# Two batches' normalisation moved into the pairs of the batches before them, and a maximum over partitions taken by TensorE

## The chip, the cores and the metric

One core of a Trainium2 chip runs the whole program. The metric is the device time of one execution in microseconds (us); three runs are shown, and the profiled execution is a fourth. TensorE (PE) multiplies, with weight loads (PEld) overlapped; VectorE (DVE), ScalarE (ACT) and GpSimd (POOL) do the elementwise work; SyncE (SP) issues most transfers.

## The reference

The input x is 4 x 512 tokens of width 128. The program computes a mixture of experts, an attention and the same mixture again, each on a layer norm of x and added to x:

```python
x = x + 0.5 * ffn(layernorm(x))      # 8 experts, top 1, capacity 320, 128 -> 512 -> 128
x = x + attn(layernorm(x))           # 16 heads of 64, causal; tanh on q, k, v and on the output
x = x + 0.5 * ffn(layernorm(x))

q, k, v = (tanh(s @ W + b) split into heads ...)
alpha = softmax(where(causal, q k^T / 8, min));  ctx = alpha v;  out = tanh(ctx @ Wo + bo)
```

## The kernel before

Every engine has its own instruction list, written out by hand in Python; the order on an engine is the order of the code, and semaphores (`wait_ge`, `then_inc`) tie the engines together. There are three stages: `experts(0)` with its routing, the attention, `experts(1)`.

The attention goes over 4 batches `b` and, in each, over 8 pairs `r` of heads. It is pipelined over pairs: every engine has a function `step(b, r)`, and in one step TensorE projects k and q of pair i (`kq`, L839), computes the scores of pair i-1 (L869), the context of pair i-2 for one head (`context`, L901 to L903), v of pair i (L849), the transposes of the context of pair i-3 (`context_t`, L655) and the context of the second head. ScalarE does the tanh (L569, L571, L577), the high half of v (L583), the exponentials (L591). Products are made exact by splitting a float32 operand into two float16 halves: VectorE casts the exponentials to their high half (`p_high`, L1371, three chunks a pair) and subtracts for the low half of two chunks (`p_low`, L1376); GpSimd subtracts for the first chunk's low half and for v's (`p_low`, `v_low`, both through L414). VectorE also normalises the context (`normalise`, L1381, L1385). In pair 3 of batches 1 to 3 the previous batch's output projection runs (`project_out`, L918), in pair 4 it is turned back and added, and statistics are taken for the second mixture (`add_and_measure`); in pairs 5 and 6 VectorE normalises it (`norm_batch`), and pair 6 or 7 transposes it (`turn_batch`).

Ahead of its projections the input of a batch must be normalised and split. That is done by five pieces of four tiles each: `x_stats` (VectorE: statistics, L1037 to L1044), `inv_std` (GpSimd: a power, L375), `x_apply` (VectorE: scale and apply into the tile `xa`, L1052 to L1060), `norm_x` and `split_x` (TensorE: four transposes into the bank `tT`, L655; ScalarE: high half, L532), `x_low` (VectorE: low half, L1360). For batch 0 they stand ahead of the attention. For batches 1, 2 and 3 the dictionaries of L67 say in which pair of batch 0 they run; they stand at the head of VectorE's step, before its casts:

```python
X_STATS, X_APPLY, X_TURN = {1: 1, 3: 2, 5: 3}, {2: 1, 4: 2, 6: 3}, {3: 1, 5: 2, 7: 3}
```

The attention's weights are scaled by a power of two taken from the largest magnitude among them. In `experts(0)` VectorE reduces along the rows (`largest`, L1326 to L1334), GpSimd takes the maximum over the partitions and hands it to all (`partition_all_reduce`, L410), and VectorE makes the scales (`scale_weights`, L1272 to L1277) and splits the weights between the experts.

Of the kernel before, what the change touches and what calls it, by code (L numbers as in the profile page):

```python
# [29 lines left out]
F32 = mybir.dt.float32  # L30
# [3 lines left out]
ALU = mybir.AluOpType  # L34
ACT = mybir.ActivationFunctionType
X_AXIS = mybir.AxisListType.X
ABSMAX = bass.bass_isa.ReduceOp.max

P = 128
NTOK = 2048  # L40
# [23 lines left out]
SCORES_IN = (2, 5, 6)  # L64


X_STATS, X_APPLY, X_TURN = {1: 1, 3: 2, 5: 3}, {2: 1, 4: 2, 6: 3}, {3: 1, 5: 2, 7: 3}  # L67
LATE, SPLITS = 5, 6
SHADOW = NPAIR - 1 - GT

# [20 lines left out]
def macaron(nc, x_d, wq, bq, wk, bk, wv, bv, wo, bo, gate_w, w1, b1, w2, b2, out):  # L91
    ctx = ExitStack()
    with ctx:
# [6 lines left out]
        def sem(name):  # L100
# [80 lines left out]

        am = sb("am", [P, 8], F32)
        amc = sb("amc", [P, 4], F32)
        Tq = [sb(f"Tq{u}", [P, GN], F32) for u in range(2)]
        Tk = [sb(f"Tk{u}", [P, GN], F32) for u in range(2)]
        Vh = [sb(f"Vh{u}", [P, GT, 2, HD + 1], F16) for u in range(2)]
# [32 lines left out]
            logit_ps dl_ready el_ready mask_ready rank_ps rank_read route_step idx_ready scattered  # L219
            w1_in0 w1_in1 w2_in0 w2_in1 xe_ps xe_ready h_ps h_ready y_ps yt_ready back_ps y_ready y_sc0 y_sc1  # L220
            cleared mean_ready centred xn_tile first_ready late_ready here_ready y_hi y_lo late_ps late_added
            xm_ready order_ready spot_ready hot_ready xn_half n_hi n_lo part_in part_ps amax_part passed amax amax_all wscale w_split w_ready
            q_ps k_ps v_ps tq tk tv v_hi v_lo
            s_ps exp_done p_hi p_lo_v p_lo_p ctx_ps rden_ready ctxn ct_ps ct_ready wo_ps yt yt_ps x_added
            x_hi x_lo""".split()
# [115 lines left out]
        def _(pool):  # L341
# [63 lines left out]
            for u in range(2):  # L405
                pool.memset(Vh[u][:, :, :, HD:HD + 1], 1.0)
            pool.iota(first[:], [[1, GN]], base=0, channel_multiplier=0,
                      allow_small_or_imprecise_dtypes=True).then_inc(S["first_ready"], 1)
            pool.wait_ge(S["amax"], 1)
            pool.partition_all_reduce(am[:, 1:2], am[:, 0:1], P, ABSMAX).then_inc(S["amax_all"], 1)  # L410
            experts(0)

            def low(dst, src, hi, done):
# [10 lines left out]
            def step(b, r, score=True, between=None, behind=None):  # L424
# [7 lines left out]
                if behind:  # L432
                    behind()

            def batch_inv_std(b):
                inv_std(NS + NG + b, 0, GT)

            def batch_dispatch(b):
                dispatch(NS + b, 1, GT * b, GT)
# [6 lines left out]
                                        X[:, at, :], None).then_inc(S["scattered"], 16)  # L446

            for r in range(NPAIR):
                step(0, r, score=r > 0, between=(lambda: inv_std(NS + X_STATS[r], 0, GT)) if r in X_STATS else None)
            pool.wait_ge(S["slots_empty"], 32)  # L450
            for r in range(NPAIR):
                step(1, r, between=(lambda: batch_inv_std(0)) if r == 4 else None)

            for b in range(2, NG):
                for r in range(NPAIR):
                    step(b, r, between=(lambda: batch_inv_std(b - 1)) if r == 4 else None,
                         behind=(lambda: dispatch_tile(b - 2, r - SHADOW - 1)) if r > SHADOW else None)
            step(NG, 0)
            batch_inv_std(NG - 1)
# [9 lines left out]
        def _(act):  # L469
# [144 lines left out]
                    copy_ct(i - 3, (r - 3) % NPAIR)  # L614

            for r in range(NPAIR):
                step(0, r, score=r > 0, turn=r > 2, between=(lambda: split_x(X_TURN[r])) if r in X_TURN else None)
            for b in range(1, NG):
                def shadow():
                    if b > 1:  # L620
                        exp_logits(NS + b - 2, 0, GT)
                    out_tanh(b - 1, tT)

                turn = 6 if b == NG - 1 else 7
                between = {SHADOW: shadow, turn: lambda: copy_xt(NG - 1 + b, 0, tT)}
                if b == NG - 1:
                    between[7] = lambda: exp_logits(NS - 1 + b, 0, GT)
                for r in range(NPAIR):
                    step(b, r, between=between.get(r))
            step(NG, 0, project=False)  # L630
# [11 lines left out]
        def _(pe):  # L642
# [49 lines left out]
            def experts(phase):  # L692
                n0, loads = E * phase, E // 2 * phase

                def gather(e, groups):
                    for g in groups:
                        gather_group(phase, e, g)

                def tokens(e):
                    pe.wait_ge(S["xm_ready"], (E - 2) * phase + e - 1)  # L700
                    pe.wait_ge(S["xe_ready"], n0 + e)
                    for j in range(2):
                        last = nc.tensor.transpose(tT[:, P * j:P * j + P], XM[e % 2][:, j, :], identf[:])
# [26 lines left out]
                def turn_back(e):  # L730

                    pe.wait_ge(S["yt_ready"], n0 + e + 1)
                    if n0 + e:
                        pe.wait_ge(S["y_ready"], n0 + e)
                    at = range(MAIN, 2 * CAP, P) if e % 2 else range(0, MAIN, P)
                    for j, o in enumerate(at):
                        last = nc.tensor.transpose(cx[:, P * j:P * j + P], YT[e // 2 % 2][:, o:o + P], identf[:])
                    last.then_inc(S["back_ps"], 1)

                if phase:  # L740
                    gather(0, (NG - 1,))
                    gather(1, (NG - 1,))
                    hidden(0)
                    hidden(1)
                    outputs(0)
                    outputs(1, lambda: tokens(2))
                    tokens(3)
                else:
                    gather(0, range(NG))
                    gather(1, (0,))  # L750
                    hidden(0)
                    gather(1, range(1, NG))
                    outputs(0)
# [214 lines left out]

            pe.wait_ge(S["w_split"], SPLITS)
            for r in range(NPAIR):  # L970
                turned = r in X_TURN
                step(0, r, score=r > 0, mix=r > 1, turn=r > 2, early=(lambda: norm_x(X_TURN[r])) if turned else None,
                     tt_read=(S["x_lo"], X_TURN[r - 1 + r % 2] + 1) if r > 2 else None)
            for b in range(1, NG):
                def shadow():
                    project_out(b - 1, tT)
                    if b > 1:
                        rank_batch(b - 2, cx)

                turn = 6 if b == NG - 1 else 7  # L980
                early = {SHADOW: shadow, 4: lambda: turn_out(b - 1), turn: lambda: turn_batch(b - 1)}
                tt_read = {SHADOW: (S["yt"], b + 1),
                           4: (S["x_added"], b),
                           turn: (S["xt_ready"], NG + b)}
                route, cx_read = {}, {}
                if b > 1:
                    route[SHADOW], cx_read[SHADOW] = lambda: route_logits(b - 2, cx), (S["rank_read"], NS + b - 1)
                if b == NG - 1:
                    route[7], cx_read[7] = lambda: route_logits(b - 1, cx), (S["dl_ready"], NS + b)
                for r in range(NPAIR):  # L990
                    step(b, r, early=early.get(r), route=route.get(r), cx_read=cx_read.get(r), tt_read=tt_read.get(r))
# [37 lines left out]
        def _(dve):  # L1029
# [115 lines left out]
            def experts(phase, between=None):  # L1145
# [95 lines left out]
                else:  # L1241
# [98 lines left out]
            def x_stats(g):  # L1340

                dve.wait_ge(gsem[g], 16)
                if g == 0:
# [68 lines left out]
            def norm_batch(n, g, halves=(0, 1)):  # L1412
                half_tiles = GT // 2
                if 0 in halves:
                    ln_scale(NS + NG - 1 + n, GT * g, 0, GT)
                for h in halves:
                    t = GT * g + half_tiles * h
                    ln_apply(XN[:, t:t + half_tiles], t, half_tiles, S["xn_half"])

            for r in range(NPAIR):  # L1420
                def between():
                    if r in X_STATS:
                        x_stats(X_STATS[r])
                    if r in X_TURN:
                        x_low(X_TURN[r])
                    if r in X_APPLY:
                        x_apply(X_APPLY[r])

                step(0, r, score=r > 0, mix=r > 1, between=between)
# [71 lines left out]
```

## Time and profile before

| what | value |
|---|---|
| runs | 440.94 us median of 3 (439.9 to 441.31) |
| the profiled execution | 440.64 us, its span 438.9 us, mean granted TensorE clock 0.978 |
| TensorE busy | 393.9 us, 90% of the span |
| VectorE busy | 316.8 us, 72% |
| ScalarE busy | 253.2 us, 58% |
| GpSimd busy | 205.5 us, 47% |

The span is from the first to the last instruction of the core; the execution's own time holds 1.7 us more. Busy shares are means over stages with different limits. A matmul's record overlaps the next one's, so TensorE busy all through a stretch doesn't by itself say that it sets the pace.

### The profile page before, as it was taken

How to read it: one execution, taken by the hardware profiler on the slowest of the kernel's cores; microseconds unless marked ns; L12 is line 12 of the kernel's file. 1: busy time of each engine (PE TensorE's matmuls, PEld its weight loads, DVE VectorE, ACT ScalarE, POOL GpSimd, SP SyncE). 2: the span in 40 equal slices, each digit the busy share in tenths (PEclk: the TensorE clock that was granted, in tenths of full speed). 3: DMA queues.
4: the chain of work that ended last, by engine and by line, in shares of the span. 5: the costliest groups of instructions: out<-in, count | busy, mean ns of one | idle time of the engine just before them, and what ended most of it. 6: DMA issues, size and time to landing. Idle time of an engine off the chain costs nothing.

```text
span 438.9 us, 11248 instructions
## 1 busy us (share of the span) xinstructions
PE 393.9 (90%) x4535; PEld 298.5 (68%) x4535; DVE 316.8 (72%) x843; ACT 253.2 (58%) x399; POOL 205.5 (47%) x173
## 2 busy tenths in 40 slices
PE   1889999577988999998999998999998979789992
PEld 1847677346877887687787686888586866557671
DVE  7787777529999977299878499877589887554321
ACT  5802555065876786477887477778386760235450
POOL 5474255247445453254353266655157560341556
PEclk9999999898999999999999999999999998989997
DMA  8943742136000000000000000000000010116621
GB/s 251 374 188 96 216 125 77 33 98 219 3 1 1 2 4 1 1 25 3 1 2 4 1 25 14 9 8 2 1 25 9 15 38 1 36 45 190 185 91 38
DMA packets 26252, 27.03 MB, mean 62 GB/s; under 512 B 2768, under 2 KB 21663, under 8 KB 25928
## 3 DMA queue, kind: packets, MB, share of 16 engines
q1 hardware_dynamic: 23766, 22.02, 16.0%
q0 software_dynamic: 2304, 4.25, 3.0%
q8 instruction: 36, 0.59, 0.6%
q14 instruction: 16, 0.13, 0.1%
q10 hardware_dynamic: 130, 0.04, 0.0%
HBM read 18.30 MB, written 9.58 MB: 64 GB/s over the span
## 4 chain that ended last, share of the span: by engine, by line
PE 65%; DVE 21%; issue 8%; ACT 2%; POOL 2%; DMA 1%; POOLq 0%; DVEq 0%; ACTq 0%
PE sc L869 8%; DVE Pl L1376 8%; DVE Ph L1371 7%; PE sc L715 7%; PE pj L724 6%; PE pj L839 6%; PE tT L918 5%; PE cx L901 4%; PE cx L903 3%; PE cx L902 3%; PE pj L849 3%; PE tT L655 3%; PE pj L869 2%; PE pj L918 2%; PE sc L648 2%
## 5 line engine op out<-in xcount | busy, mean ns | idle before, releaser
L869 PE MATMUL sc<-Tq,Tk 64*128 64x128 f32 (+2 forms) x640 | 78.6, 345 | 0.0
L901 PE MATMUL cx<-Vh,Ph 128*128 128x65 f16 x630 | 65.7, 197 | 12.3 <-DVE Pl L1376 7.9
L901 PEld LDWEIGHTS cx<-Vh,Ph 128*128 128x128 f16 x630 | 58.3, 98 | 18.5 <-POOL Vl L414 7.6
L869 PEld LDWEIGHTS sc<-Tq,Tk 64*128 64x128 f32 x640 | 62.3, 187 | 11.6
L902 PE MATMUL cx<-Vl,Ph 128*128 128x64 f16 x630 | 65.5, 195 | 0.0
L903 PE MATMUL cx<-Vh,Pl 128*128 128x65 f16 x630 | 65.2, 195 | 0.0
L1371 DVE CAST Ph<-Pf 128x1024 f16<-128x1024 f32 (+1 forms) x48 | 49.6, 1036 | 14.6 <-ACT Pf L591 14.4
L902 PEld LDWEIGHTS cx<-Vl,Ph 128*128 128x128 f16 x630 | 58.7, 100 | 0.5 <-issue 0.3
L903 PEld LDWEIGHTS cx<-Vh,Pl 128*128 128x128 f16 x630 | 58.8, 99 | 0.0
L504 ACT ACTIVATE hT<-sc,RT 128x320 f32<-128x320 f32 x64 | 33.7, 527 | 30.6 <-PE sc L715 30.0
L1371 DVE CAST Ph<-Wf 128x1024 f16<-128x1024 f32 (+1 forms) x48 | 43.9, 915 | 6.6 <-ACT Wf L591 6.6
L414 POOL TENSOR_TENSOR Vl<-Tv,Vh 128x512 f16<-128x512 f32 x16 | 20.2, 1263 | 59.7 <-ACT Vh L583 59.7
L414 POOL TENSOR_TENSOR Pl<-Wf,Ph 128x1024 f16<-128x1024 f32 x16 | 34.8, 2177 | 20.9 <-DVE Ph L1371 20.9
L414 POOL TENSOR_TENSOR Pl<-Pf,Ph 128x1024 f16<-128x1024 f32 x16 | 35.0, 2185 | 16.6 <-DVE Ph L1371 16.5
L591 ACT ACTIVATE Wf<-sc,pshift 128x1024 f32<-128x1024 f32 x32 | 35.6, 1113 | 9.9 <-PE sc L869 7.2
L591 ACT ACTIVATE Pf<-sc,pshift 128x1024 f32<-128x1024 f32 x32 | 35.5, 1113 | 7.8 <-PE sc L869 5.3
L869 PE MATMUL pj<-Tq,Tk 64*128 64x128 f32 x256 | 38.8, 272 | 0.0
L569 ACT ACTIVATE Tk<-pj,am 128x512 f32<-128x512 f32 x32 | 22.0, 687 | 28.8 <-PE pj L839 28.8
L715 PE MATMUL sc<-xeT,W 128*128 128x320 f32 x128 | 37.2, 435 | 1.5 <-issue 0.8
L414 POOL TENSOR_TENSOR Vl<-Wf,Vh 128x512 f16<-128x512 f32 x16 | 21.9, 1371 | 33.0 <-ACT Vh L583 32.9
L1376 DVE TENSOR_TENSOR Pl<-Wf,Ph 128x1024 f16<-128x1024 f32 (+1 forms) x32 | 36.5, 1140 | 0.5
L724 PE MATMUL pj<-hT,W 128*128 128x320 f32 x128 | 36.8, 433 | 0.0
(247 smaller groups left out, 991.5 us busy)
## 6 DMA issues: line engine op xcount, KB each, us to landing
W<-in_L_ffn_w SPq DMA_DIRECT2D x32, 256.0 KB, 3.1
disp<-empty SPq DMA_DIRECT2D x2, 1320.0 KB, 7.7
XE<-disp SPq DMA_DIRECT2D x18, 132.0 KB, 2.4
X<-xmid SPq DMA_DIRECT2D x4, 256.0 KB, 3.5
out<-X SPq DMA_DIRECT2D x4, 256.0 KB, 2.3
XR<-disp SPq DMA_DIRECT2D x18, 33.0 KB, 2.2
X<-in_L_attn_states SPq DMA_DIRECT2D x2, 256.0 KB, 3.3
X<-in_L_attn_states SPq DMA_DIRECT2D x1, 512.0 KB, 4.9
```

The lines of the kernel that those rows point to most:

```text
L414: pool.tensor_tensor(dst, src, hi, ALU.subtract).then_inc(done, 1)
L504: act.activation(hT[e % 2][:, ft, :], hbank[ft][:, 0:CAP], ACT.Relu, bias=RT[:, B1_COL + k:B1_COL + k + 1]).then_inc(S["h_ready"], 1)
L591: act.activation(Pf[u][:, :, at], source, ACT.Exp, scale=0.125, bias=pshift[:]).then_inc(S["exp_done"], 1)
L715: mm(hbank[ft][:, 0:CAP], W1[e % 2][:, P * ft:P * ft + P], xeT[e % 2][:], start=True, stop=True).then_inc(S["h_ps"], 1)
L724: last = mm((pj0, pj1)[e % 2][:, 0:CAP], W2[e % 2][:, ft, :], hT[e % 2][:, ft, :], start=ft == 0, stop=ft == FT - 1)
L869: m = mm(score_bank(h, c)[:, o + x:o + y], Tk[u][half(h), q:q + P], Tq[u][half(h), q + x:q + y], start=False, stop=last and (c, h) != (2, 0))
L901: mm(bank[:, o:o + HD + 1], Ph[u][:, h, a:a + P], Vh[u][:, kt, h, :], start=kt == 0, stop=False)
L902: mm(bank[:, o:o + HD], Ph[u][:, h, a:a + P], Vl[u][:, kt, h, :], start=False, stop=False)
L903: last = mm(bank[:, o:o + HD + 1], Pl[u][:, h, a:a + P], Vh[u][:, kt, h, :], start=False, stop=kt == qt)
L918: last = mm(ps[:], Wf[:, 3072 + P * r:3072 + P * r + P], CT[:, r, :], start=r == 0, stop=r == NPAIR - 1)
L1371: dve.tensor_copy(Ph[u][:, :, at], Pf[u][:, :, at]).then_inc(S["p_hi"], 1)
L1376: dve.tensor_tensor(Pl[u][:, :, at], Pf[u][:, :, at], Ph[u][:, :, at], ALU.subtract).then_inc(S["p_lo_v"], 1)
```

## The change

Three things change. First, the five pieces for batch 1 are spread over pairs 1, 3 and 5 of batch 0; those for batch 2 move to pairs 0, 1 and 2 of batch 1, those for batch 3 to pairs 0, 1 and 2 of batch 2. The keys of the dictionaries become (batch, pair), and the order of the norms' semaphore counts follows (`X_NORM`, `B_NORM`). Within a VectorE step the order statistics, low, apply becomes statistics, apply, low. Second, the maximum over partitions leaves GpSimd: TensorE transposes the column of maxima into one row, VectorE reduces the row to one value, TensorE multiplies a row of ones by it, which puts it on all partitions, and the scaling reads it from there. Third, waits follow: TensorE's `turn_back(0)` waits for the scaling's first step, and the wait for `x_low` ahead of `context_t` stands only in pairs that turn a batch.

```diff
-X_STATS, X_APPLY, X_TURN = {1: 1, 3: 2, 5: 3}, {2: 1, 4: 2, 6: 3}, {3: 1, 5: 2, 7: 3}
+X_STATS, X_APPLY, X_TURN = {(0, 1): 1, (1, 0): 2, (2, 0): 3}, {(0, 3): 1, (1, 1): 2, (2, 1): 3}, {(0, 5): 1, (1, 2): 2, (2, 2): 3}
+
+X_NORM, B_NORM = (NS, NS + 1, NS + 2, NS + 4), (NS + 3, NS + 5, NS + 6, NS + 7)
...
@@ gpsimd
-            pool.wait_ge(S["amax"], 1)
-            pool.partition_all_reduce(am[:, 1:2], am[:, 0:1], P, ABSMAX).then_inc(S["amax_all"], 1)
...
+            def x_inv_std(g):
+                inv_std(X_NORM[g], 0, GT)
...
-                step(0, r, score=r > 0, between=(lambda: inv_std(NS + X_STATS[r], 0, GT)) if r in X_STATS else None)
+                step(0, r, score=r > 0, between=(lambda: x_inv_std(X_STATS[0, r])) if (0, r) in X_STATS else None)
...
-                step(1, r, between=(lambda: batch_inv_std(0)) if r == 4 else None)
+                step(1, r, between=(lambda: batch_inv_std(0)) if r == 4 else (lambda: x_inv_std(2)) if r == 0 else None)
...
-                    step(b, r, between=(lambda: batch_inv_std(b - 1)) if r == 4 else None,
+                    early = (lambda: x_inv_std(X_STATS[b, r])) if (b, r) in X_STATS else None
+                    step(b, r, between=(lambda: batch_inv_std(b - 1)) if r == 4 else early,
@@ scalar
+                if b < NG - 1:
+                    between[2] = lambda: split_x(X_TURN[b, 2])
@@ tensor, in experts
+                def turn_max():
+
+                    pe.wait_ge(S["amax"], 1)
+                    nc.tensor.transpose(tT[0:1, TOP:TOP + P], am[:, 0:1], identf[:]).then_inc(S["amax_row"], 1)
+
+                def spread_max():
+                    pe.wait_ge(S["onesf_set"], 1)
+                    pe.wait_ge(S["amax_one"], 1)
+                    mm(cx[:, TOP:TOP + 1], onesf[:], am[0:1, 1:2], start=True, stop=True).then_inc(S["amax_all"], 1)
...
                     if n0 + e:
                         pe.wait_ge(S["y_ready"], n0 + e)
+                    else:
+                        pe.wait_ge(S["wscale"], 1)
...
                     outputs(0)
+                    turn_max()
                     hidden(1)
+                    spread_max()
                     tokens(2)
@@ tensor, the attention
-                step(0, r, score=r > 0, mix=r > 1, turn=r > 2, early=(lambda: norm_x(X_TURN[r])) if turned else None,
-                     tt_read=(S["x_lo"], X_TURN[r - 1 + r % 2] + 1) if r > 2 else None)
+                step(0, r, score=r > 0, mix=r > 1, turn=r > 2, early=(lambda: norm_x(X_TURN[0, r])) if turned else None,
+                     tt_read=(S["x_lo"], X_TURN[0, r] + 1) if turned else None)
...
+                if b < NG - 1:
+                    early[2] = lambda: norm_x(X_TURN[b, 2])
+                    tt_read[2] = (S["x_lo"], X_TURN[b, 2] + 1)
@@ vector, in experts
                 gathered(1)
+                if not phase:
+                    dve.wait_ge(S["amax_row"], 1)
+                    dve.tensor_reduce(am[0:1, 1:2], tT[0:1, TOP:TOP + P], X_AXIS, ALU.max).then_inc(S["amax_one"], 1)
                 normalise_rows(2)
...
-                s.done(dve.tensor_scalar(am[:, 2:3], am[:, 1:2], 1e-30, None, ALU.max))
+                s.done(dve.tensor_scalar(am[:, 2:3], cx[:, TOP:TOP + 1], 1e-30, None, ALU.max))
@@ vector, the attention
+            def norm_next(b, r):
+
+                if (b, r) in X_STATS:
+                    x_stats(X_STATS[b, r])
+                if (b, r) in X_APPLY:
+                    x_apply(X_APPLY[b, r])
+                if (b, r) in X_TURN:
+                    x_low(X_TURN[b, r])
...
-                    step(b, r, between=between.get(r))
+                    step(b, r, between=between.get(r, lambda: norm_next(b, r)))
```

## Rows read from the trace of the kernel before

**Rows 1.** Busy time by stretch, one pair each: PE, PEld, DVE, ACT, POOL; clock.

```profile
109.37:117.04 7.67, 7.67 (x129) 6.40 (x126) 7.49 (x22) 6.32 (x9) 4.08 (x4) 1.00 0.01 2
117.04:125.77 8.73, 7.40 (x125) 5.93 (x122) 8.45 (x17) 5.83 (x8) 3.33 (x3) 1.00 0.01 2
125.77:133.88 8.11, 7.78 (x129) 6.38 (x125) 7.86 (x22) 6.32 (x9) 4.90 (x4) 1.00 0.01 2
133.88:142.40 8.52, 7.40 (x124) 5.93 (x121) 8.24 (x17) 5.83 (x8) 3.50 (x3) 1.00 0.01 2
142.40:150.01 7.61, 7.61 (x129) 6.44 (x125) 6.98 (x11) 6.30 (x9) 4.32 (x3) 1.00 0.01 3
...
185.78:193.38 7.60, 7.60 (x128) 6.42 (x125) 6.88 (x22) 5.83 (x9) 3.59 (x3) 1.00 0.13 37
193.38:201.20 7.82, 7.35 (x124) 5.93 (x121) 7.33 (x14) 5.86 (x9) 4.25 (x3) 1.00 0.01 2
201.20:209.10 7.90, 7.23 (x125) 5.99 (x121) 7.48 (x12) 5.82 (x8) 3.99 (x3) 1.00 0.01 2
209.10:216.70 7.60, 7.60 (x128) 6.43 (x125) 5.78 (x10) 6.31 (x10) 3.44 (x3) 1.00 0.01 2
216.70:223.87 7.17, 7.17 (x124) 5.97 (x121) 5.57 (x10) 5.83 (x9) 3.56 (x2) 1.00 0.01 3
...
329.30:338.41 9.11, 7.40 (x124) 5.93 (x121) 8.63 (x16) 5.85 (x9) 6.03 (x4) 1.00 0.03 9
```

**Rows 2.** The chain of waits, 128 to 146 us: start, length, what.

```profile
139.35 0.85 DVE xa L1060 x3
...
142.57 1.30 PE pj L839 x6
```

**Rows 3.** VectorE's timeline, pairs 0/3 and 0/4: start, length, instruction.

```profile
112.82 0.29 DVE L1037 BATCH_NORM_STATS2 st<-X 128x6 f32<-128x128 f32 x1
...
114.22 0.68 DVE L1360 TENSOR_TENSOR XL<-tT,XH 128x512 f16<-128x512 f32 x1
114.83 0.68 DVE L1371 CAST Ph<-Pf 128x1024 f16<-128x1024 f32 x1
...
119.87 1.35 DVE L1371 CAST Ph<-Pf 128x512 f16<-128x512 f32 x1
...
121.86 0.15 DVE L1052 TENSOR_TENSOR ra<-r 128x4 f32<-128x4 f32 x1
...
123.48 0.68 DVE L1371 CAST Ph<-Wf 128x1024 f16<-128x1024 f32 x1
```

**Rows 4.** GpSimd's timeline, `v_low` of three pairs.

```profile
112.64 1.24 POOL L414 TENSOR_TENSOR Vl<-Tv,Vh 128x512 f16<-128x512 f32 x1 [3.04 <-ACT Vh L583]
...
119.82 1.12 POOL L414 TENSOR_TENSOR Vl<-Wf,Vh 128x512 f16<-128x512 f32 x1 [2.10 <-ACT Vh L583]
...
196.17 1.18 POOL L414 TENSOR_TENSOR Vl<-Tv,Vh 128x512 f16<-128x512 f32 x1 [1.23 <-ACT Vh L583]
```

**Rows 5.** VectorE's timeline, pairs 1/3 to 1/5.

```profile
182.80 0.69 DVE L1371 CAST Ph<-Pf 128x1024 f16<-128x1024 f32 x1 [7.83 <-ACT Pf L591]
...
191.04 0.69 DVE L1371 CAST Ph<-Wf 128x1024 f16<-128x1024 f32 x1
...
196.40 1.50 DVE L1376 TENSOR_TENSOR Pl<-Wf,Ph 128x512 f16<-128x512 f32 x1
...
198.92 0.69 DVE L1371 CAST Ph<-Pf 128x1024 f16<-128x1024 f32 x1
```

**Rows 6.** GpSimd's timeline in `experts(0)`: the maximum over partitions.

```profile
45.55 0.38 POOL L410 PARTITION_ALL_REDUCE am<-am  x1 [5.98 <-issue]
```

**Rows 7.** VectorE's timeline in `experts(0)`, around that maximum.

```profile
44.87 0.48 DVE L1176 COPY xeT<-tT 128x320 f32<-128x320 f32 x1
...
45.96 0.15 DVE L1273 TENSOR_SCALAR am<-am 128x1 f32<-128x1 f32 x1 [0.48 <-POOL am L410]
```

**Rows 8.** TensorE's timeline in `experts(0)`: `hidden(2)`.

```profile
45.59 2.39 PE L715 MATMUL sc<-xeT,W 128*128 128x320 f32 x8 [0.79 <-issue]
```

More of the change, by code:

```diff
@@ L36 @@
 X_AXIS = mybir.AxisListType.X
-ABSMAX = bass.bass_isa.ReduceOp.max
 P = 128
@@ L57 @@
 NEG = -30000.0
+TOP = 3 * P
 LN_PSHIFT = float(np.log(16.0))
@@ L183, in macaron @@
         amc = sb("amc", [P, 4], F32)
+        onesf = sb("onesf", [1, P], F32)
         Tq = [sb(f"Tq{u}", [P, GN], F32) for u in range(2)]
@@ L221, in macaron @@
             cleared mean_ready centred xn_tile first_ready late_ready here_ready y_hi y_lo late_ps late_added
-            xm_ready order_ready spot_ready hot_ready xn_half n_hi n_lo part_in part_ps amax_part passed amax amax_all wscale w_split w_ready
+            xm_ready order_ready spot_ready hot_ready xn_half n_hi n_lo part_in part_ps amax_part passed onesf_set amax amax_row amax_one amax_all wscale w_split w_ready
             q_ps k_ps v_ps tq tk tv v_hi v_lo
@@ L433, in step @@
                     behind()
+            def x_inv_std(g):
+                inv_std(X_NORM[g], 0, GT)
             def batch_inv_std(b):
-                inv_std(NS + NG + b, 0, GT)
+                inv_std(B_NORM[b], 0, GT)
             def batch_dispatch(b):
@@ L616, in _ @@
             for r in range(NPAIR):
-                step(0, r, score=r > 0, turn=r > 2, between=(lambda: split_x(X_TURN[r])) if r in X_TURN else None)
+                step(0, r, score=r > 0, turn=r > 2, between=(lambda: split_x(X_TURN[0, r])) if (0, r) in X_TURN else None)
             for b in range(1, NG):
@@ L970, in _ @@
             for r in range(NPAIR):
-                turned = r in X_TURN
-                step(0, r, score=r > 0, mix=r > 1, turn=r > 2, early=(lambda: norm_x(X_TURN[r])) if turned else None,
-                     tt_read=(S["x_lo"], X_TURN[r - 1 + r % 2] + 1) if r > 2 else None)
+                turned = (0, r) in X_TURN
+                step(0, r, score=r > 0, mix=r > 1, turn=r > 2, early=(lambda: norm_x(X_TURN[0, r])) if turned else None,
+                     tt_read=(S["x_lo"], X_TURN[0, r] + 1) if turned else None)
             for b in range(1, NG):
@@ L1280, in _ @@
             dve.memset(carry[:], 0.0).then_inc(S["carry0"], 1)
+            dve.memset(onesf[:], 1.0).then_inc(S["onesf_set"], 1)
             dve.memset(empty[:], 0.0).then_inc(S["cleared"], 1)
@@ L1347, in x_stats @@
                     dve.wait_ge(S["late_added"], 1)
-                ln_stats(NS + g, GT * g, 0, GT)
+                ln_stats(X_NORM[g], GT * g, 0, GT)
             def x_apply(g):
-                ln_scale(NS + g, GT * g, 0, GT)
+                ln_scale(X_NORM[g], GT * g, 0, GT)
                 if g:
@@ L1414, in norm_batch @@
                 if 0 in halves:
-                    ln_scale(NS + NG - 1 + n, GT * g, 0, GT)
+                    ln_scale(B_NORM[n - 1], GT * g, 0, GT)
                 for h in halves:
@@ L1418, in norm_batch @@
                     ln_apply(XN[:, t:t + half_tiles], t, half_tiles, S["xn_half"])
-            for r in range(NPAIR):
[L1421 to L1429, printed above, removed]
+            def norm_next(b, r):
[5 more added lines that the diff above has]
+                    x_low(X_TURN[b, r])
+            for r in range(NPAIR):
+                step(0, r, score=r > 0, mix=r > 1, between=lambda: norm_next(0, r))
             dve.wait_ge(S["carry0"], 2)
             def batch_stats(b):
-                ln_stats(NS + NG + b, GT * b, 0, GT)
+                ln_stats(B_NORM[b], GT * b, 0, GT)
             for b in range(1, NG):
```

## The prediction

> **What bounds the kernel now.** I call pair b/r the pair r of heads in batch b, both counted from 0 as in the code, S the three-step statistics of one batch (`x_stats`), A its scaling and application (`x_apply`), L its low half (`x_low`). I first read the busy time per pair. A pair that nothing delays takes 7.17 us, with TensorE busy all through; the same pair with four more transposes takes 7.60 [rows 1]. The pairs 0/3 to 0/7 take 7.67, 8.73, 8.11, 8.52 and 7.61, together 40.64; VectorE is busy 7.49, 8.45, 7.86, 8.24 and 6.98 of them, against 5.57 in the plain pair [rows 1]. Three of the five hold a `norm_x`, so TensorE alone would need 5 x 7.17 + 3 x 0.43 = 37.14; 3.50 us are VectorE's. The chain of waits says the same: it runs through VectorE (139.35, the application of batch 3's rows) and goes over to TensorE's projection at 142.57, where the extra work ends [rows 2]. So the stretch from 109 to 142 us is VectorE's, the plain pairs of batches 1 to 3 are TensorE's.
>
> VectorE's timeline of pairs 0/3 and 0/4 gives the prices [rows 3]: S from 112.82 to 114.22 is 1.40, L to the first cast at 114.83 is 0.61, A from 121.86 to 123.48 is 1.62. One batch costs 3.63 us; the change removes none of it.
>
> **Batch 0: what goes.** Before, 0/3 holds S+L, 0/4 A, 0/5 S+L, 0/6 A, 0/7 L; after, 0/1 S (as before), 0/3 A and 0/5 L remain. Two `norm_x` leave it, each four transposes, 0.43 on TensorE (7.60 - 7.17).
>
> 0/6 and 0/7 become plain, 7.17 each; 0/5 keeps its transposes, and its L of 0.61 fits in the 7.17 - 5.57 = 1.60 that VectorE has spare in a plain pair, so 7.60. The dispute is 0/3 and 0/4. A now follows the low parts of 0/3, just when GpSimd begins `v_low`. S met that there and was not held: `v_low` began at 112.64, and S still took 1.40 [rows 3, 4]. Others are held: the cast at 119.87 took 1.35 beside the `v_low` of 119.82, the subtraction at 196.40 took 1.50 beside the one of 196.17, and each ended only after its `v_low` had [rows 3 to 5]. A beside `v_low` is in no row. Its first operation has two SBUF inputs, as the held subtraction has, so I take it as held: about 1.1 (the `v_low` of 119.82 took 1.12 [rows 4]) + 1.62 = 2.7 where 2.01 stood. Against that, A is gone from 0/2, but the second normalisation of that step waits for a context that ends at 109.37, where 0/3 begins [rows 1], so only part of its 1.62 arrives; I estimate 0.4 to 0.5 of the 3.45 from there to S at 112.82. So 0/3 is not shortened: 7.9, the length of pair 1/6 [rows 1], in which the low parts come late too; and 0/4, which has no extra left but starts behind, the same 7.9. Sum: 7.9 + 7.9 + 7.60 + 7.17 + 7.17 = 37.74, a gain of 2.90.
>
> Bounds: if A is not held, 0/3 is 7.17 and 0/4 about 7.67 (half a microsecond of late low parts), sum 36.78, gain 3.86; with no lag at all 36.28, gain 4.36. If the lag stays through 0/4 and 0/5 at 8.52 and 8.11 as now, 38.87, gain 1.77.
>
> The Trainium skill (SBUF — State Buffer, "Who interferes with whom") has it that a VectorE instruction with two SBUF inputs, or in a two-port mode, and a GpSimd instruction that reads SBUF exclude each other, and the later one waits to the end. The rows of the held cast and the unheld S agree; by that rule A is held and the gain is the 2.9, without it 3.9.
>
> **Batches 1 and 2: what comes.** Each gets S in pair 0, A in pair 1, L and `norm_x` in pair 2, all plain pairs today. Everything that a step issues: on VectorE 3.63 us; on GpSimd one power operation between `v_low` and `p_low`, with `p_low` queued behind it, for which the second cast on VectorE and TensorE's context wait; on ScalarE one `split_x` between the tanh and `v_high`; on TensorE four transposes, and a wait for L ahead of the context's transposes. No DMA is issued, and the rows of x landed long before, so the waits on them cost nothing.
>
> The nearest sequence is 1/4 to 1/6: an addition and S, half of A, the other half of A. It loses nothing in 1/4's own length, 7.60 with its four transposes [rows 1], but leaves the first cast at 191.04, and the last low part of that step ends at 196.40 + 1.50 = 197.90, 4.52 into pair 1/5 [rows 5]. There the half A (to the first cast at 198.92, 1.1 us) makes 1/5 7.82, 0.65 over plain [rows 1, 5]. My step is the same with S in front and the whole A, 1.62, in place of 1.1: both stand on the chain from the low parts through the first cast to the context's second half, so pair 1/1 is 7.82 + 0.51 = 8.33. Pair 1/0 stays 7.17: S's 1.40 lies within the 1.60 spare. In 1/2 the last low part starts, as in 0/5, just ahead of `v_low`, which `split_x` moves later, and L lies ahead of a cast that waits for its exponentials: 7.60, the transposes alone. From 1/3 on nothing is left, since the output projection there lets VectorE rest (7.83 us ahead of the cast at 182.80 [rows 5]). Together 7.17 + 8.33 + 7.60 = 23.10 against 21.51: +1.59 a batch, +3.18 for both.
>
> Bounds a batch: 0.43 (transposes alone, VectorE's work all hidden) to 1.94 + 0.43 + 0.73 = 3.10. The 1.94 is pair 3/5, which holds a whole A behind late low parts and takes 9.11; the 0.73 is pair 1/6 at 7.90 [rows 1]. I take 1.59 since 1/4's step, like mine, has no indirect DMA on GpSimd and 3/4's has.
>
> **The weights' maximum.** Removed: GpSimd's all-reduce, which starts only at 45.55, 5.98 after its engine went idle, takes 0.38, and for which VectorE waits 0.48 at 45.96 [rows 6, 7]. That wait lies beside TensorE's `hidden(2)`, running from 45.59 [rows 8]; nothing on the path waits for it, so its end gains 0. Added: a transpose and a one-column product on TensorE, a reduction of 128 values on VectorE while it waits for rows of `XE`. The path goes through TensorE: `hidden(2)` waits 0.79 [rows 8] for the copy of 44.87 [rows 7], which waits for the transposes that the two new instructions precede. At 0.11 each (a quarter of 0.43) that is +0.2, and TensorE is busy from there on, so it stays. Neither the one-row reduction nor the one-column product is in a row: from 0 (they slip into the 0.79) to 0.6 (VectorE's reduction waits a round trip). The new wait of `turn_back(0)` for the first scaling step is over at 46.1 by the row of now [rows 7], while `hidden(2)` ahead of it lasts 2.39 from 45.59.
>
> **Sum.** -2.90 + 3.18 + 0.2 = +0.48. The profiled execution took 440.64, so 441.1; the median of the runs is 440.94, 0.30 above it, which makes 441.4. I predict 441.3, which is no change within 0.3% (1.3 us), about what a measurement here can tell.
>
> **Rivals.**
> Faster: VectorE's spare time in batches 1 and 2 hides most. A is not held in 0/3 (gain 3.86) and the whole A costs no more than the half (0.65 + 0.43 a batch, 2.16): -1.5, 439.3. For it: three pairs of 1.60 spare hold 4.8 us, more than 3.63. Against: 1/4 to 1/6 have as much spare and lose 1.38. With that gain it decides where a batch costs under 1.2.
> Slower: the lag of S carries through A as in 3/5. A late low part meets `v_low`, A comes behind it, the first cast comes so late that the context's second half waits: 1.94 + 0.43 = 2.37 a batch, 4.74, less 2.90, plus 0.2: +2.0, 442.9. For it: the row of 3/5. Against: 1/5's 7.82. It decides where a batch costs over 2.0.
> The batch 0 gain is not there: 0/3 to 0/5 stay VectorE's, gain 1.77 with all else as forecast: +1.6, 442.5.
> The maximum's new path costs the full 0.6: +0.4, which alone changes no verdict.
>
> **Chances.** Forecast 0.52, faster rival 0.20, slower rival 0.18, small gain in batch 0 0.10. The forecast's own bounds stay mostly within 1.3 us of the median. Range 439.2 to 443.0: from the faster rival to the slower. Faster 0.20, same 0.52, slower 0.28.
>
> **What would show it.** Pair lengths in the changed profile: 0/3 and 0/4 near 7.9, 0/6 and 0/7 at 7.17; 1/1 and 2/1 near 8.3, 1/0 and 2/0 at 7.17, 1/2 and 2/2 at 7.60; A in 0/3 stretched from 1.62 to about 2.7; `hidden(2)` some 0.2 later. It is wrong if 1/1 is under 7.9 or over 8.9, if A in 0/3 takes 1.62, or if the end of the experts before the attention moves by over 0.6.

## The result and the profile after

The changed kernel takes 438.64 us in the median of 11 runs (436.49 to 439.96); the kernel before, run beside it on the same chip, 440.94. The ratio is 0.9941, its 95% interval 0.9924 to 0.9957: by it 2.6 us faster, where 441.3 and no change were forecast. The profiled execution took 439.94, its span is 438.2.

Busy time by stretch in the changed kernel, one pair each from 0/2 to 1/2 (after the length: PE, PEld, DVE, ACT, POOL; clock), beside the pairs of [rows 1]:

```profile
101.29:108.91 7.62, 6.96 (x114) 5.55 (x115) 6.87 (x8) 5.88 (x8) 4.62 (x3) 1.00 0.49 194
108.91:116.82 7.91, 7.34 (x124) 5.92 (x121) 7.70 (x17) 5.83 (x8) 2.89 (x2) 1.00 0.01 2
116.82:124.92 8.10, 7.23 (x125) 5.99 (x121) 7.17 (x10) 5.82 (x8) 3.94 (x3) 1.00 0.01 2
124.92:132.53 7.61, 7.61 (x129) 6.44 (x126) 5.97 (x11) 6.33 (x10) 3.26 (x2) 1.00 0.01 2
132.53:139.70 7.17, 7.17 (x125) 5.97 (x121) 5.58 (x10) 5.83 (x9) 3.57 (x2) 1.00 0.01 2
...
146.87:154.04 7.17, 7.17 (x125) 5.97 (x121) 6.31 (x21) 5.83 (x9) 3.81 (x3) 1.00 0.01 2
154.04:162.30 8.26, 7.40 (x124) 5.93 (x121) 7.78 (x16) 5.86 (x9) 4.12 (x3) 1.00 0.01 2
162.30:169.91 7.61, 7.61 (x129) 6.44 (x126) 6.97 (x11) 6.30 (x9) 4.32 (x3) 1.00 0.01 3
```

Pair by pair this is the forecast: 7.91 and 8.10 (7.9 and 7.9), 7.61, 7.17; then 7.17, 8.26, 7.61 (7.17, 8.33, 7.60). What was not forecast is the row above them: 0/2 takes 7.62 where 10.45 stood. These two rows can't be compared by themselves: in this execution TensorE is at half clock (1.2 GHz, a granted clock of 0.50) from the start of 0/0 at 89.15 to 96.5, and 0/0 and 0/1 together take 12.14 where 9.52 stood; in the execution of the kernel before it was at half clock in 0/2. The comparison is made below, from a mark on VectorE.

VectorE's timeline in pair 0/3: A behind the low parts, beside the answer to [rows 3].

```profile
111.46 0.69 DVE L1404 TENSOR_TENSOR Pl<-Wf,Ph 128x512 f16<-128x512 f32 x1
112.07 1.08 DVE L1076 TENSOR_TENSOR ra<-r 128x4 f32<-128x4 f32 x1
...
113.58 1.11 DVE L1084 TENSOR_SCALAR xa<-X 128x127 f32<-128x127 f32 x4
114.61 0.69 DVE L1399 CAST Ph<-Pf 128x1024 f16<-128x1024 f32 x1
```

and GpSimd's `v_low` beside it:

```profile
111.69 1.44 POOL L415 TENSOR_TENSOR Vl<-Tv,Vh 128x512 f16<-128x512 f32 x1 [2.83 <-ACT Vh L588]
```

Its first operation takes 1.08, not 0.15, and ends with `v_low`, at 113.13. From 112.07 to the cast at 114.61 it is 2.54, against the 2.7 of the forecast. That is the rule of the Trainium skill (SBUF — State Buffer, "Who interferes with whom") that the prediction weighed, and the trace agrees.

The maximum in the changed kernel, beside [rows 6 to 8]; first VectorE's timeline:

```profile
41.58 0.28 DVE L1278 TENSOR_REDUCE am<-tT 1x1 f32<-1x128 f32 x1 [1.38 <-PE tT L709]
...
44.84 0.48 DVE L1200 COPY xeT<-tT 128x320 f32<-128x320 f32 x1
...
45.37 0.15 DVE L1300 TENSOR_SCALAR am<-cx 128x1 f32<-128x1 f32 x1
```

and TensorE's:

```profile
41.27 0.27 PE L709 MATMUL tT<-identf,am 128*1 128x128 f32 x1
...
43.63 0.38 PE L714 MATMUL cx<-am,onesf 1*128 1x1 f32 x2
...
45.55 2.39 PE L732 MATMUL sc<-xeT,W 128*128 128x320 f32 x8 [1.07 <-issue]
```

`hidden(2)` starts at 45.55 (45.59 before): the transpose of 41.27 and the products of 43.63 have ended before its wait of 1.07 begins. VectorE reads the spread maximum at 45.37 without a wait.

### The profile page after: what moved, and what is told of

Read it like the earlier page. It is cut to its first block, busy times and chain, and to the rows that moved or that the text cites. A ratio compares the mean times of both kernels' runs of the same rounds, so it can differ in the third digit from the quotient of the medians.

```text
span 438.2 us, 11254 instructions
## 1 busy us (share of the span) xinstructions
PE 392.5 (90%) x4538; PEld 297.7 (68%) x4538; DVE 317.0 (72%) x845; ACT 253.4 (58%) x399; POOL 204.9 (47%) x172
## 4 chain that ended last, share of the span: by engine, by line
PE 65%; DVE 20%; issue 7%; ACT 3%; POOL 3%; DMA 2%; SPq 0%; POOLq 0%; DVEq 0%; ACTq 0%
PE sc L890 9%; DVE Pl L1404 8%; PE pj L860 7%; PE sc L732 6%; DVE Ph L1399 5%; PE pj L741 5%; PE tT L939 5%; PE cx L922 4%; PE pj L870 4%; PE cx L924 4%; PE tT L662 4%; PE cx L923 4%; PE pj L890 2%; PE pj L939 2%; PE sc L883 2%
## 5 line engine op out<-in xcount | busy, mean ns | idle before, releaser
L890 PEld LDWEIGHTS sc<-Tq,Tk 64*128 64x128 f32 x640 | 62.3, 187 | 11.6
L415 POOL TENSOR_TENSOR Vl<-Tv,Vh 128x512 f16<-128x512 f32 x16 | 18.9, 1180 | 60.4 <-ACT Vh L588 60.3
L415 POOL TENSOR_TENSOR Pl<-Pf,Ph 128x1024 f16<-128x1024 f32 x16 | 34.1, 2132 | 24.3 <-DVE Ph L1399 24.3
L415 POOL TENSOR_TENSOR Pl<-Wf,Ph 128x1024 f16<-128x1024 f32 x16 | 35.7, 2231 | 13.7 <-DVE Ph L1399 13.7
L1399 DVE CAST Ph<-Wf 128x1024 f16<-128x1024 f32 (+1 forms) x48 | 39.1, 815 | 3.9 <-ACT Wf L596 3.6
L1404 DVE TENSOR_TENSOR Pl<-Wf,Ph 128x1024 f16<-128x1024 f32 (+1 forms) x32 | 39.3, 1228 | 0.5
```

The lines of the kernel that those rows point to most:

```text
L415: pool.tensor_tensor(dst, src, hi, ALU.subtract).then_inc(done, 1)
L890: m = mm(score_bank(h, c)[:, o + x:o + y], Tk[u][half(h), q:q + P], Tq[u][half(h), q + x:q + y], start=False, stop=last and (c, h) != (2, 0))
L1399: dve.tensor_copy(Ph[u][:, :, at], Pf[u][:, :, at]).then_inc(S["p_hi"], 1)
L1404: dve.tensor_tensor(Pl[u][:, :, at], Pf[u][:, :, at], Ph[u][:, :, at], ALU.subtract).then_inc(S["p_lo_v"], 1)
```

## The experiments

Each kernel was timed beside the kernel before on the same chip. The medians come from several chips, on which the kernel before took 440.34 to 441.1, so compare the ratios. Only order and place of work change, except in `no_apply`, which leaves work out, and in `busy_before` and `busy_after`, which add nine products.

| kernel | median, us | ratio to before | S to first low part of 0/2 | S to 1/0 |
|---|---|---|---|---|
| before (profiled) | 440.94 | | 13.19 | 52.58 |
| control | 441.15 | 0.9981 (0.9957 to 1.0005) | 14.42 | 54.79 |
| max_only | 439.71 | 0.9963 (0.9943 to 0.9982) | 14.50 | 54.85 |
| max_again | 439.94 | 0.9982 (0.9957 to 1.0007) | 13.20 | 53.55 |
| busy_before | 441.0 | 1.0005 (0.9983 to 1.0026) | 14.76 | 55.11 |
| no_apply | 437.44 | 0.9939 (0.9919 to 0.9958) | 11.57 | 50.83 |
| move_only | 439.12 | 0.9960 (0.9938 to 0.9982) | 12.21 | 49.20 |
| after (profiled) | 438.64 | 0.9941 (0.9924 to 0.9957) | 13.04 | 50.03 |
| after_again | 439.24 | 0.9952 (0.9929 to 0.9976) | 12.74 | 49.75 |
| busy_after | 438.1 | 0.9945 (0.9924 to 0.9966) | 11.58 | 48.57 |
| apply_in_2 | 438.13 | 0.9948 (0.9925 to 0.9972) | 13.18 | 48.70 |
| apply_in_4 | 437.23 | 0.9939 (0.9915 to 0.9962) | 11.57 | 47.70 |
| shadow | 434.5 | 0.9879 (0.9849 to 0.9909) | 12.84 | 49.83 |
| both | 433.37 | 0.9821 (0.9796 to 0.9845) | 11.58 | 47.71 |

The last two columns come from each profiled execution: from the start of S of batch 1 in pair 0/1 to VectorE's first subtraction in step 0/2, and to the start of pair 1/0. S is the mark because it waits, by the code, for rows of x that the experts write, and starts 7.0 to 8.0 us after the attention does, another time in each execution. A stretch at half clock (1.2 GHz) that overlaps pair 0/0 or 0/1 delays the first low part: 11.6 becomes 12.2 to 13.0, and 13.2 becomes 14.4 to 14.8. Like is compared with like below.

**The change taken apart, and a control.** `control` is the kernel before under another name; `max_only` and `max_again` are one kernel, before with the new maximum; `move_only` has the new places and GpSimd's maximum; `after_again` is the changed kernel.

```diff
 max_only, max_again: before, and of the change only
+                    turn_max() ... spread_max()
-            pool.partition_all_reduce(am[:, 1:2], am[:, 0:1], P, ABSMAX).then_inc(S["amax_all"], 1)
 move_only: before, and of the change only
+X_STATS, X_APPLY, X_TURN = {(0, 1): 1, (1, 0): 2, (2, 0): 3}, {(0, 3): 1, (1, 1): 2, (2, 1): 3}, {(0, 5): 1, (1, 2): 2, (2, 2): 3}
```

> The kernel before, unchanged, timed against itself, so that the granted clock of each of its executions is seen. Theory of the sum (the pair lengths carry the whole change): 440.9, clock about 0.978 in all executions. Theory of the clock (the rest of the gain is in where TensorE is granted half its clock): its executions have a clock of 0.975 to 0.982, below the 0.980 to 0.996 of the changed kernel's.

> Only the maximum over partitions goes through TensorE; all five pieces of the norm stay where they were. Theory of the sum: 0.2 to 0.6 us slower than before, 441.1 to 441.5, at the same clock. Rival, the maximum is the gain: GpSimd's late all-reduce held something that the profile hides, then 1.5 to 2.5 us faster, about 439. Theory of the clock: the added TensorE work does not change the idle stretches, so the clock stays near 0.978 and the time within 0.6 of before.

> Only the norms of batches 2 and 3 move; the maximum stays on GpSimd. Theory of the sum: pairs 0/3 to 0/7 shorter by 2.7, pairs 0 to 2 of batches 1 and 2 longer by 1.3 to 1.6 each, so 0.3 to 0.5 faster or no change, 440.5 to 441. Theory of the clock: TensorE no longer waits for VectorE in batch 0, the half-clock stretch at 105 us goes, the mean clock rises to 0.985 or more, and the time is 438 to 439. If the maximum is the gain: within 0.5 of before.

> The changed kernel again, on the same chip as the other three: 438.6 by its earlier runs, clock 0.980 to 0.996, with executions of a higher clock faster: 0.010 of the mean clock was worth about 2 us among the earlier ones (438.2 at 0.980, 436.1 at 0.988, 434.8 at 0.996). By the theory of the sum the time does not go with the clock.

> The maximum over partitions alone, a second time. If its 1.2 us are a gain of its own: 439.7 again, with a mean clock near 0.987. If they came from where the half-clock stretches fell in twelve executions: 440.5 to 441.3, clock near 0.981.

The control's interval holds 1, and the gain comes again: 0.9952. The move alone gives 0.9960, 1.8 us of it, and not by a higher clock: the median granted clock of its executions is 0.977, the control's 0.981. The maximum alone gives 0.9963 once and 0.9982 once, its second interval reaching over 1. So the move carries most, and the maximum shows no cost; its gain is small and not settled by these two.

**A in 0/2 left out.** `no_apply` is the kernel before with the scaling and application of batch 1 not done at all (its rows are never normalised); only the semaphores are counted.

```diff
             def x_apply(g):
+                if g == 1:
+                    dve.sem_inc(S["scale_step"], 3)
+                    dve.sem_inc(S["xa_ready"], GT)
+                    return
```

> The kernel before with one step left out: in pair 0/2 VectorE does not scale and apply the rows of batch 1 (1.62 us of its work); batch 1 then reads the rows that stand in the tile. As forecast (that step is hidden by TensorE, whose context of 0/2 ends when it ends): 0.2 to 0.5 us faster. Rival, the step is paid in full and more, since in most executions TensorE is at half clock in pairs 0/0 and 0/1 and at full clock in 0/2, so that VectorE is the late one there and its low parts then meet GpSimd's subtraction: 1.6 to 2.6 faster, pair 0/3 near 7.9 in place of 9.08, pairs 0/0 to 0/3 near 27.5 in place of 29.6.

0.9939 is 2.7 us, as much as the whole change, and above the 0.2 to 0.5 of the forecast's own step. VectorE's timeline of `max_again` (the order of before) and of `busy_after` (the changed order), neither with half clock between the rows, shows why. First `max_again`:

```profile
96.31 0.29 DVE L1050 BATCH_NORM_STATS2 st<-X 128x6 f32<-128x128 f32 x1 [6.45 <-issue]
...
102.56 1.50 DVE L1393 TENSOR_TENSOR Pl<-Pf,Ph 128x512 f16<-128x512 f32 x1
103.98 0.15 DVE L1065 TENSOR_TENSOR ra<-r 128x4 f32<-128x4 f32 x1
...
105.59 0.68 DVE L1388 CAST Ph<-Wf 128x1024 f16<-128x1024 f32 x1
...
106.74 2.30 DVE L1388 CAST Ph<-Wf 128x1024 f16<-128x1024 f32 x1
...
109.50 1.22 DVE L1393 TENSOR_TENSOR Pl<-Wf,Ph 128x1024 f16<-128x1024 f32 x1
...
111.09 1.65 DVE L1393 TENSOR_TENSOR Pl<-Wf,Ph 128x512 f16<-128x512 f32 x1
```

Then `busy_after`:

```profile
96.26 0.29 DVE L1062 BATCH_NORM_STATS2 st<-X 128x6 f32<-128x128 f32 x1 [7.05 <-issue]
...
102.51 1.49 DVE L1405 TENSOR_TENSOR Pl<-Pf,Ph 128x512 f16<-128x512 f32 x1
103.92 0.68 DVE L1400 CAST Ph<-Wf 128x1024 f16<-128x1024 f32 x1
105.24 0.18 DVE L1410 RECIPROCAL rden<-cx 128x4 f32<-128x4 f32 x1 [0.64 <-PE cx L925]
...
105.80 1.57 DVE L1400 CAST Ph<-Wf 128x1024 f16<-128x1024 f32 x1
...
107.83 1.22 DVE L1405 TENSOR_TENSOR Pl<-Wf,Ph 128x1024 f16<-128x1024 f32 x1
...
109.42 0.69 DVE L1405 TENSOR_TENSOR Pl<-Wf,Ph 128x512 f16<-128x512 f32 x1
```

GpSimd's `p_low` of that step, in `max_again`:

```profile
106.35 2.14 POOL L413 TENSOR_TENSOR Pl<-Wf,Ph 128x1024 f16<-128x1024 f32 x1 [2.84 <-DVE Ph L1388]
```

and in `busy_after`:

```profile
104.68 2.14 POOL L415 TENSOR_TENSOR Pl<-Wf,Ph 128x1024 f16<-128x1024 f32 x1 [1.23 <-DVE Ph L1400]
```

From S to the first low part of 0/2 it is 13.19 with A and 11.57 without: 1.62, all of A. A stands ahead of the first cast, and `p_low` waits for that cast. The second cast ends 0.55 after `p_low` in both (at 109.04 and 107.37), and the low part follows it. Without A, VectorE does wait for TensorE's context, 0.64 ahead of 105.24; but the second cast behind it is held by the same `p_low` to 107.37, so this wait costs nothing. `no_apply` has the same 0.64 and the same 11.57. VectorE, with the GpSimd subtractions that hold it, sets the pace there. With A there is a further price: the last low part is held by `v_low` and takes 1.65, not 0.69.

**Is it the clock ahead of the attention?** In both kernels TensorE's stretches at half clock fall elsewhere in each execution. Nine products of no use were put where TensorE waits for the first normalised rows.

```diff
+            keep_busy(9, sc[0])
             pe.wait_ge(S["var_ready"], NS + 1)
```

> The kernel before with nine dummy products on TensorE in the 2.4 us that it idles ahead of the attention. If the half-clock stretch at 85 to 97 us comes from that idle time and costs the later pairs: the stretch goes, pairs 0/0 to 0/2 start as in the first profile (0/0 in 3.14), time 1 to 2 us less, 439 to 440. If the stretch does not depend on it or costs nothing: 441, within 0.5 of before.

> The changed kernel with the same nine products. If the change's gain over the forecast is due to the half-clock stretch ahead of VectorE's work, it shrinks here: the changed kernel falls by less than the other, 438 to 439, and the difference between the two kernels is 0.5 to 1.5 us. If the move is worth the same at any clock, the difference stays at 2 to 2.4 us.

1.0005 and 0.9945: the change gains 0.6% with the products as without. By itself that doesn't settle the question, since the products didn't remove the stretch: the profile of `busy_before` still has 6.8 us of it at 89.3. The executions with no half clock from S to 1/0 settle it: 53.55 in `max_again`, 48.57 in `busy_after`, 4.98 less at full clock. So the gain is not that stretch's.

**A elsewhere.**

```diff
-{(0, 3): 1, (1, 1): 2, (2, 1): 3}
+{(0, 2): 1, (1, 1): 2, (2, 1): 3}     apply_in_2
+{(0, 4): 1, (1, 1): 2, (2, 1): 3}     apply_in_4
```

> The changed kernel with the scaling and application A of batch 1 put back into pair 0/2; statistics stay in 0/1, the low half in 0/5, batches 2 and 3 and the maximum stay as changed. My corrected theory: at full clock A lengthens 0/2 only from 8.72 to about 9.0 (the 8.72 of busy_after against the 9.01 of max_again), and what made it cost 1.7 in the kernel before was the S and L that met the late low parts in 0/3; those are gone, so 0/3 takes 7.2 to 7.6 in place of 7.92, 0/4 7.17 to 7.6 in place of 8.10, and pairs 0/3 to 0/7 sum to 36.3 to 37.2 against 37.95: the time is 0.5 to 1.3 us under the changed kernel, some 437.5 to 438.5 where the kernel before takes 440.7. Rival: A costs 1.7 in 0/2 whatever follows it; then 0/0 to 1/0 takes 56.20 + 1.7 less the 0.8 to 1.6 that 0/3 and 0/4 lose without A, 56.3 to 57.1, and the time is the changed kernel's 439 or up to 1 us above it. The forecast's own step: 0/2 holds at 10.45 for the context even at full clock.

> The changed kernel with A of batch 1 moved one pair later, to 0/4. Corrected theory: 0/2 stays at 8.7 at full clock, 0/3 holds no extra work and takes 7.2 to 7.5, its low parts end in time, and A at the head of 0/4 fills the 1.60 that VectorE has spare there: 0/4 7.2 to 7.7, 0/5 7.6 to 7.8. Pairs 0/3 to 0/7 sum to 36.4 to 37.3 against 37.95, A takes about 1.6 as nothing of GpSimd lies under it: 0.6 to 1.5 us under the changed kernel. Rival: the 0.75 and 0.93 that pairs 0/3 and 0/4 have over plain come from the short fill of the pipeline (late low parts out of 0/2) and not from A; then 0/3 and 0/4 stay together at 15.5 to 16.0 and the time is the changed kernel's.

`apply_in_2` is not faster than the changed kernel (1/0 comes 48.70 after S, 48.57 in `busy_after`): the rival has it, A costs its 1.6 in 0/2, and its absence from 0/3 gives as much back. So what the change gained in 0/2 was not gained by leaving that place; the work that follows it in 0/3, S and L, had to go too. In `apply_in_4` 0/3 is plain, 7.17, and 1/0 comes 0.87 earlier than in `busy_after`; that is in the expected range, though A was held again. In the time it doesn't show: 0.9939 against the changed kernel's 0.9941. VectorE's timeline of `apply_in_4`:

```profile
109.13 0.69 DVE L1404 TENSOR_TENSOR Pl<-Wf,Ph 128x512 f16<-128x512 f32 x1
110.77 0.69 DVE L1399 CAST Ph<-Pf 128x1024 f16<-128x1024 f32 x1 [0.95 <-ACT Pf L596]
...
116.89 1.08 DVE L1076 TENSOR_TENSOR ra<-r 128x4 f32<-128x4 f32 x1
```

The idle 0.95 is new: VectorE has caught up, and waits for the exponentials.

**Work moved to where VectorE rests.** In pair 3 of batches 1 to 3 VectorE rests 7.83 us [rows 5]. `shadow` puts S and A of batches 2 and 3 there, GpSimd's power ahead of its `v_low`, and the transposes, the split and L into pair 5; `both` has A of batch 1 in 0/4 as well.

```diff
-{(0, 1): 1, (1, 0): 2, (2, 0): 3}, {(0, 3): 1, (1, 1): 2, (2, 1): 3}, {(0, 5): 1, (1, 2): 2, (2, 2): 3}
+{(0, 1): 1, (1, 3): 2, (2, 3): 3}, {(0, 3): 1, (1, 3): 2, (2, 3): 3}, {(0, 5): 1, (1, 5): 2, (2, 5): 3}
...
+                if b and (b, r) in X_STATS:
+                    x_inv_std(X_STATS[b, r])
                 if score:
                     v_low(i - 1, 1 - u)
```

> The changed kernel with statistics and application of batches 2 and 3 in pair 3 of batches 1 and 2, where VectorE rests 7.8 us while TensorE makes the output projection, GpSimd's power ahead of its low half of v there, and the four transposes with split and low half in pair 5. Corrected theory: pairs 0 to 2 of batches 1 and 2 go back from 23.05 to 21.51, pair 3 stays as it is, and 1/5 and 2/5 grow by the transposes and the low half, 0.4 to 1.1 each; together -0.8 to -2.2 us, the time 436.5 to 438.3 where the kernel before takes 440.7. Rival: VectorE's pair 5 already holds half an application and is late (7.82), so the low half carries its lag into pairs 6 and 7 and batches 1 and 2 lose 1.5 or more there: no gain or slower than the changed kernel.

> The two edits together: A of batch 1 in pair 0/4, and statistics and application of batches 2 and 3 in pair 3 of batches 1 and 2 with their low half in pair 5. If the gains lie in different stretches, as the corrected theory has it, they add: 0/0 to 1/0 as in apply_in_4 (55.3 with no half-clock stretch in it), pairs 0 to 2 of batches 1 and 2 at 21.51 and pairs 3 to 7 of them as in shadow (45.10 and 46.21); the time is 0.4 to 1.2 us under shadow's, 433.3 to 434.3 where the kernel before takes 440.4. Rival: the earlier end of batch 0 makes transfers or GpSimd's work late further on, and the time is shadow's 434.5 or above.

0.9879 and 0.9821: each is faster than the changed kernel and the one before, with intervals that don't meet the changed kernel's. VectorE's timeline of `shadow` in pair 1/3:

```profile
170.61 0.29 DVE L1062 BATCH_NORM_STATS2 st<-X 128x6 f32<-128x128 f32 x1
...
173.22 0.16 DVE L1077 TENSOR_TENSOR ra<-r 128x4 f32<-128x4 f32 x1 [1.13 <-POOL r L378]
...
178.52 0.69 DVE L1400 CAST Ph<-Pf 128x1024 f16<-128x1024 f32 x1 [3.57 <-ACT Pf L597]
```

and the busy time of its pairs 1/3 and 1/5 (columns as above):

```profile
167.46:181.50 14.04, 14.04 (x141) 9.01 (x138) 8.53 (x28) 6.53 (x10) 4.27 (x3) 1.00 0.01 2
...
189.10:197.06 7.96, 7.78 (x129) 6.39 (x126) 7.48 (x15) 6.34 (x10) 4.51 (x3) 1.00 0.01 2
```

S and A stand in the rest and leave 3.57 of it; the pair keeps its 14.04. Pairs 0 to 2 of batches 1 and 2 are back at 21.51. Pair 1/5 has grown by 0.13 only (7.83 in the changed kernel), since TensorE's transposes fill time in which it waited for VectorE (it is busy 7.78 of 7.96 now, 7.35 of 7.83 before), and 2/5 has shrunk from 8.60 to 7.98. That is why `shadow` gained more than was expected of it, 5.3 us over the kernel before by the ratio against 2.4 to 4.2: pair 5 was counted at 0.4 to 1.1 a batch. In `both` the stretches are those of `apply_in_4` and `shadow`, as expected: 1/0 comes 47.71 after S. By the ratio it is 7.9 us faster than the kernel before (interval 6.8 to 9.0), where 6.1 to 7.1 were expected.

## Why the prediction was wrong

**What held.** The pairs 0/3 to 0/7 sum to 37.96 (37.74 forecast), a batch costs 1.53 in its pairs 0 to 2 (1.59 forecast), A in 0/3 is held. The slower rival, the small gain in batch 0 and the full price of the maximum (0.6) fell; the faster rival had the sign, by another mechanism: A is held and the whole A in 1/1 does cost more than the half.

**The step that failed: "A is gone from 0/2, but the second normalisation of that step waits for a context that ends at 109.37, where 0/3 begins [rows 1], so only part of its 1.62 arrives".** All of it arrives at the first low part. VectorE's timeline of the kernel before has it, from S in 0/1 on; the number in brackets would be an idle time:

```profile
97.43 0.29 DVE L1037 BATCH_NORM_STATS2 st<-X 128x6 f32<-128x128 f32 x1 [7.45 <-issue]
...
103.69 1.49 DVE L1376 TENSOR_TENSOR Pl<-Pf,Ph 128x512 f16<-128x512 f32 x1
105.10 0.15 DVE L1052 TENSOR_TENSOR ra<-r 128x4 f32<-128x4 f32 x1
...
107.86 2.29 DVE L1371 CAST Ph<-Wf 128x1024 f16<-128x1024 f32 x1
110.08 0.17 DVE L1381 RECIPROCAL rden<-cx 128x4 f32<-128x4 f32 x1
...
110.62 1.22 DVE L1376 TENSOR_TENSOR Pl<-Wf,Ph 128x1024 f16<-128x1024 f32 x1
```

The reciprocal of 110.08 has no idle time in front: it follows a cast that ends there, and waits for no context. VectorE does not rest once from 97.43 to the end of 0/3, so, with the GpSimd subtractions that hold it, it is the bound from 0/1 on, not from 0/3. `no_apply` shows it: what leaves VectorE there shortens the path. The wait for a context that I assumed does appear when A goes, as 0.64 at the first normalisation, and is hidden behind GpSimd's `p_low`. The busy time of 0/2 in that execution says the same:

```profile
98.92:109.37 10.45, 8.35 (x114) 7.11 (x115) 10.24 (x17) 5.87 (x8) 7.52 (x4) 0.84 0.63 226
```

VectorE is busy 10.24 of 10.45; I had looked for its pace in 0/3 to 0/7 alone and read 0/2 by the end of one context. The granted clock there is 0.84: TensorE ran at half clock from 105.4 to 108.8, and the profile hid something else. `v_low` came late enough for the last low part to take 0.69 (it starts at 112.21, `v_low` at 112.64 [rows 4]). In `control`, `max_only`, `max_again` and `busy_before`, none of which has half clock there, it takes 1.64 to 1.66, and 1/0 comes 40.35 to 40.37 after the first low part of 0/2, in the profiled execution 39.39. In the changed order it is 36.99 to 37.01. So batch 0 gains 1.62 + (40.35 - 36.99 = 3.36) = 4.98, where I had 2.90. The 2.08 between them are A's 1.62 in 0/2 and 0.46 behind it, where the held low part was missing from the one profile that I read.

**The maximum, forecast at +0.2.** At `hidden(2)` it costs nothing in the changed kernel's profile. In three of the nine profiles that have it (`max_again`, `busy_after`, `apply_in_2`) `hidden(1)` runs later, the copy of `xeT` waits 0.31 to 0.55 for TensorE's transposes, and `hidden(2)` starts at 45.95 to 46.06. So the forecast's path exists; in the mean of the nine `hidden(2)` starts at 45.68, in that of the five kernels with the all-reduce at 45.54. More is gained elsewhere. The chain of waits ahead of the attention in the kernel before:

```profile
78.12 0.08 POOLq L375 x2
78.20 6.24 issue
...
85.33 1.06 POOL r L375
```

and in the changed kernel:

```profile
77.66 0.98 POOL xmid L400
78.64 6.38 issue
...
85.06 1.05 POOL r L378
```

GpSimd's power `r`, the first of its arithmetic after the maximum, starts 0.93 after VectorE's last statistics before, 0.08 after the change. That lag is 0.63 to 1.31 in the five profiles of kernels with the all-reduce, and 0.08 or 0.09 in the nine without; in every later power it is 0.08. The two entries of GpSimd's queue at 78.12 with the power's line are on the chain only with the all-reduce, and 6.24 to 6.26 follow them in all five; the 6.38 of the changed kernel is another thing, a wait that ends with VectorE's statistics (84.98). S follows this power by 11.5 to 12.1 in all fourteen profiles. It starts at 97.00 in the mean of the five and at 96.47 in the mean of the nine: 0.5 gained, though single executions overlap (96.52 to 97.43, 95.97 to 96.96). The Trainium skill (GPSIMD Engine Reference, "Instruction dispatch") says that the first call of a freshly loaded GpSimd kernel pays some 6 us without an instruction to be seen. The 5.98 idle ahead of the all-reduce [rows 6] and the 6.24 here agree; that the second is such a load for the way back is my reading of it, and no run shows it. I priced the all-reduce by VectorE's wait behind it and never asked what GpSimd's next instruction pays.

**The sum anew.** -4.98 (batch 0, forecast -2.90) + 2 x 1.53 (forecast 3.18) - 0.5 (the maximum, forecast +0.2) = -2.4. Measured: -2.6 by the ratio, interval -3.4 to -1.9. `no_apply` by the same counting: 1.62 + (40.35 - 39.26) = 2.7; measured 0.9939, 2.7. `move_only`: -1.9; measured -1.8.

What stays open: `max_only` gained 1.6, over the 0.5, while `max_again` gained 0.8. Pair 1/1 takes 7.17 in both and 7.39 in `before`, `control` and `busy_before`, which is 0.2 of it; the cause of that stays open. Their profiles also differ from before's from the start of pair 3/7 on (91.25 and 90.88 to the end, 92.89 in before), where they lack the half-clock stretches at 361 and 385 us. It is not shown that the maximum's route makes these rarer: the changed kernel and `busy_after`, which have it too, show such stretches, at 359 and 357 us.

## What to carry to other kernels

Before you say that an engine's removed work is hidden, look for idle time in front of its next instructions: where there is none over several pairs, suspect that engine of being the bound, whatever wait its neighbour shows, and take the work out to see. A wait that then appears need not cost: the 0.64 here ended while the next cast was held anyway. Put moved work where the timeline has idle time in brackets, not where busy shares leave room: 7.83 us of rest in one place took S and A for nothing, while three pairs with 1.60 each lost 1.53. And price an instruction that needs other code on its engine by what the engine's next ordinary instruction pays too.

## What was not expected of the hardware

- GpSimd's lag behind the all-reduce: 5.98 us ahead of it, and 0.6 to 1.3 us on the path 40 us later.
- The half-clock stretches begin elsewhere in each execution: at 84.9, 105.4, 361.4 and 385.3 us in the profiled execution of before (3.41 long each, and a longer one from 433 to the end), at 90.3 (6.83) and not near 105 in `control`, the same code. With the one at 105.4 an instruction was not held that is held in four executions without it, and so one profile gave a wrong price.
- A subtraction of VectorE in pair 2/5 took 2.27 in the changed kernel and 0.69 in `shadow`, where it starts at another time against GpSimd. Part of that pair's 8.60 hangs on this order; it is no chance, as the pair takes 8.57 to 8.60 in all twelve profiles but those of `shadow` and `both` (7.98 and 7.99).
